# Attention and expert layer: where the loads of the max operands stand in the DMA queue's order

### Which function is being tuned?

```python
def attention(x, W_qkv, b_qkv, W_o, b_o):        # x: (4, 1024, 128), 16 heads of 8
    qkv = (x @ W_qkv.T + b_qkv).reshape(b, t, 3, 16, 8)
    Q, K, V = moveaxis(qkv, 2, 0)                # each to (b, heads, t, 8)
    scores = einsum('bhqd,bhkd->bhqk', Q, K) / sqrt(8)
    attn = softmax(scores + causal, axis=-1)
    return einsum('bhqk,bhkd->bhqd', attn, V).reshape(b, t, 128) @ W_o.T + b_o
x = layernorm(x + attention(x, ...))
x = layernorm(x + expert_layer(x, ...))          # gated MLP and product-key experts
```

### Which lines change?

The sync engine's `group(n)` no longer begins with the load of Qx and Kx for group n+2. That load is a function of its own, and it is issued for group n+3 between the store of the first output half and the store of the row maxima. The wait is the same in kind: all max products of the group that used the half before have been read. The load for group 2 stands ahead of the loop, and the last two groups of the loop's tail have none.

```diff
-                    def group(n, u, last):
-                        if last < 1:
-
-                            sp.wait_ge(mx_read, CPG * (n + 1))
-                            load_parts(sp, Qx[:, u], Kx[:, u], bass.ds(n + 2, 1), xop_loaded[u])
-                        if last < 2:
-
-                            sp.wait_ge(s_ready, SPG * n + ONE)
-                            load_parts(sp, Qa[:, 1 - u], Ka[:, 1 - u], bass.ds(n + 1, 1), sop_loaded[1 - u])
+                    def load_next_max(n, u):
+
+                        sp.wait_ge(mx_read, CPG * (n - 1))
+                        load_parts(sp, Qx[:, u], Kx[:, u], bass.ds(n, 1), xop_loaded[u])
+
+                    def group(n, u, ahead):
+                        sp.wait_ge(s_ready, SPG * n + ONE)
+                        load_parts(sp, Qa[:, 1 - u], Ka[:, 1 - u], bass.ds(n + 1, 1), sop_loaded[1 - u])
                         store_o(n, 0)
-                        if last < 2:
-                            m_rows(n + 1, 1 - u, bass.ds(n + 1, 1))
+                        if ahead:
+                            load_next_max(n + 3, 1 - u)
+                        m_rows(n + 1, 1 - u, bass.ds(n + 1, 1))
                         store_o(n, 1)
 
-                    with sp.Fori(0, GROUPS // 2 - 1) as i:
+                    load_next_max(2, 0)
+                    with sp.Fori(0, GROUPS // 2 - 2) as i:
                         for u in range(2):
-                            group(2 * i + u, u, 0)
-                    group(GROUPS - 2, 0, 1)
+                            group(2 * i + u, u, True)
+                    group(GROUPS - 4, 0, True)
+                    group(GROUPS - 3, 1, False)
+                    group(GROUPS - 2, 0, False)
```

### What did one profiled run look like?

One profiled execution on the slowest core, in us unless ns is written; L12 is line 12 of the kernel. 1 busy time (PEld: TensorE's weight loads), 2 busy tenths in 40 slices (PEclk: granted clock), 3 DMA queues, 4 the chain that ended last, 5 costly groups with the idle time before them and its releaser, 6 DMA issues. The chain is left out here.

```text
span 906.4 us, 17620 instructions
## 1 busy us (share of the span) xinstructions
PE 755.0 (83%) x4345; PEld 330.6 (36%) x4345; DVE 685.1 (76%) x2289; ACT 567.9 (63%) x926; POOL 424.3 (47%) x468
## 2 busy tenths in 40 slices
PE   5758998798899889889889889868787887887865
PEld 3431232232233232223223222133364554554455
DVE  6769997697797787788778788006788888888883
ACT  3530466565666555665556667836797887888872
POOL 8654121121122122112112112236899999999984
PEclk9865799999999999999999999978899999999987
DMA  6756515524532542552462363020001011010000
GB/s 188 220 141 164 107 38 108 120 55 88 129 71 61 130 99 46 116 110 59 91 129 51 81 130 79 33 69 26 24 1 36 0 36 35 1 36 12 1 13 24
DMA packets 58954, 67.05 MB, mean 74 GB/s; under 512 B 15488, under 2 KB 33536, under 8 KB 58880
## 3 DMA queue, kind: packets, MB, share of 16 engines
q1 hardware_dynamic: 53120, 62.35, 29.6%
q10 hardware_dynamic: 5184, 2.36, 0.9%
q0 software_dynamic: 576, 1.57, 0.6%
HBM read 46.73 MB, written 19.53 MB: 73 GB/s over the span
## 5 line engine op out<-in xcount | busy, mean ns | idle before, releaser
L694 ACT ACTIVATE probs<-ps 128x384 f32<-128x384 f32 (+2 forms) x384 | 291.8, 810 | 219.8 <-PE ps L748 179.8
L665 POOL TENSOR_SCALAR_AFFINE_SELECT probs<-probs 128x256 f32<-128x256 f32 x256 | 103.3, 409 | 414.6 <-ACT probs L694 412.4
L716 PE MATMUL ps<-Kx,Qx 128*128 128x512 bf16 (+3 forms) x768 | 236.7, 352 | 56.2 <-DMA Kx<-k_scr 40.9
L804 DVE CUSTOM_DVE_ANT_0 junk<-ps,tri 128x256 bf16<-128x256 f32 (+3 forms) x512 | 229.1, 488 | 41.3 <-PE ps L716 23.5
L748 PE MATMUL ps<-Qa,Ka 128*128 128x512 bf16 (+3 forms) x768 | 191.7, 336 | 4.6 <-ACT probs L694 4.0
L808 DVE TENSOR_REDUCE mx<-ps 128x1 f32<-128x512 f32 x256 | 160.4, 683 | 46.0 <-PE ps L716 45.7
L734 PE MATMUL ps<-probs,Vg 128*9 128x512 f32 (+3 forms) x1536 | 161.1, 493 | 1.0 <-ACT Os L679 0.5
L716 PEld LDWEIGHTS ps<-Kx,Qx 128*128 128x128 bf16 x768 | 70.2, 98 | 246.0 <-DVE mx L804 129.9
L963 POOL TENSOR_TENSOR S<-sim 128x1024 f32<-128x1024 f32 x64 | 120.7, 1910 | 10.3 <-ACT sim L1026 5.3
L1215 DVE SCALAR_TENSOR_TENSOR A<-S,T,ps 128x511 f32<-128x511 f32 x128 | 90.2, 741 | 11.6 <-ACT ps L1037 10.4
L748 PEld LDWEIGHTS ps<-Qa,Ka 128*128 128x128 bf16 x768 | 62.8, 99 | 87.9 <-ACT probs L694 51.8
(11 more groups left out here) (115 smaller groups left out, 874.1 us busy)
## 6 DMA issues: line engine op xcount, KB each, us to landing
Qx<-q_scr SPq DMA_DIRECT2D x48, 192.0 KB
Kx<-k_scr SPq DMA_DIRECT2D x48, 192.0 KB
Qa<-q_scr SPq DMA_DIRECT2D x48, 192.0 KB
Ka<-k_scr SPq DMA_DIRECT2D x48, 192.0 KB
o_scr<-Os SPq DMA_DIRECT2D x32, 256.0 KB, 2.1
q_scr<-qs SPq DMA_DIRECT2D x34, 128.0 KB, 3.0
k_scr<-qs SPq DMA_DIRECT2D x18, 128.0 KB, 3.2
xin<-in_L_attn_x_dram ACTq DMA_DIRECT2D x8, 256.0 KB, 4.0
```

The source lines that it names most:

```text
L665: pool.affine_select(out=diag, in_=diag, compare_op=ALU.is_ge, fill=0.0, base=0, pattern=[[0, 2], [1, P]], channel_multiplier=-1).then_inc ...
L694: act.activation(probs[:, k % 2, hh, 0:width], ps[:, bank:bank + 2, :].rearrange("p a c -> p (a c)")[:, 0:width], ACT.Exp, scale=SM_SCALE) ...
L716: pe.matmul(ps[:, X_BANK + f % X_SLOTS, 0:c1 - c0], Qx[:, u, hh, P * i:P * (i + 1)], Kx[:, u, hh, c0:c1], start=True, stop=True).then_inc( ...
L804: dve.tensor_tensor_reduce(out=junk[:, f % 4, 0:w], in0=src, in1=tri[:, CHUNK - w:CHUNK], scale=1.0, scalar=-BIG, op0=ALU.add, op1=ALU.max ...
```

### How long did it take before?

| | before |
|---|---|
| median of 3 runs | 915.29 us (912.81 to 917.9) |
| profiled execution, own time | 907.97 us |
| profiled execution, span | 906.4 us |
| TensorE busy (matmul) | 755.0 us, 83% |
| VectorE busy | 685.1 us, 76% |
| ScalarE busy | 567.9 us, 63% |
| GpSimd busy | 424.3 us, 47% |
| mean granted TensorE clock | 0.923 |

### What happened to the run time?

Run time went down by 5.8%.

The changed kernel takes 860.1 us (median of four runs, 857.05 to 861.56) against 914.05 us for the kernel before (four runs, 906.65 to 917.9): a ratio of 0.9415, 95% interval 0.9348 to 0.9481, so about 54 us less.

The account below looks back on a forecast made before the run. No single engine was taken as the bound; each attention group stops once for a transfer. From 915.3 us, 43 us of waits came off and 7 and 3 us for late row maxima were added: 882 us, range 870 to 902.

Parts of the forecast that it names:

- The direction and the cause: Attention groups: faster, chance 0.88, because max-operand loads left only after the store at 326.45, their half free long before.
- so I drop the whole wait: 14 groups x 3.1 = 43 us: TensorE's wait for max operands in each attention group: loads sent a whole group ahead remove it, 43 us.
- The Kx row: Profile row of TensorE's waits for the max operands: 40.9 us over 13 waits, 3.1 us each.
- the sum: Forecast total for the kernel: 915.3 - 43 + 7 + 3 = 882 us.
- That the row maxima's store lands about where it did: Row maxima's store, queued behind six max loads: still near 312.9 in the earlier group, perhaps 0 to 1 us later.
- The deduction for row maxima that come late: Next group's first score, spare time almost used: 0.5 us a group, 7 us, plus 3 us once in the first group.
- VectorE as the next limit: Attention groups: VectorE is 76% busy over the span, so TensorE can use an earlier operand.
- The way to a slower kernel: Loads ahead of row maxima drain slower than estimated: rows 5 us later in 14 groups, about 945 us; slower, chance 0.06.

Follow-up runs that it names:

- the kernel whose max loads ran up to the turn: Changed kernel with the max-operand loads put behind the row maxima's store and fetch, still ahead of the second output half's store: 865.07 us, ratio 0.946.

### Why was the prediction wrong?

The direction and the cause were right: TensorE stopped once a group, 40.9 us in 13 waits, for max operands whose half had long been free, and the earlier load ends that. The main cause of the 54 us is this one wait, with what came behind it. With the loads left in their old place but TensorE reading other, older data, so that it waited for none of them, the kernel took 861.4 us against 860.1 us with the change.

The number was wrong: 882 us was forecast, with 870 as the low end, and 860.1 us measured. The step that failed is "so I drop the whole wait: 14 groups x 3.1 = 43 us", which priced a stop of TensorE at its recorded length and put what came behind it at nothing. The row was read rightly but for the count (40.9 us, 13 waits and not 14), and it did go. The runs showed two things beside it:

- **The clock.** Behind 7 of the 13 stops the granted TensorE clock fell to 0.50 for about three microseconds; those groups show about 1.4 us more TensorE time for the same 193 matmuls (28.8 to 29.3 us against 27.4 to 27.7). After the change no group has such a dip. With 12 needless matmuls in the stop, which keep the clock at 1.00 and bring no operand earlier, the kernel before became 12 us (profiled spans) to 19 us (medians) faster. The Trainium skill, "TensorE: Matmul & The Clock Gate", section "Loop structure matters more than you think", warns that a loop that waits long for a transfer before every matmul leaves TensorE cold; the trace agrees for these seven stops, with 0.50 behind one of 3.05 us, and shows six stops without a dip.
- **VectorE's loop.** Before, TensorE waited another 6.7 us in six waits for VectorE, which stood 1.8 to 2.1 us every second group where its loop turns. After the change 1.2 us of such waits are left. The Kx row did not hold this term and the sum had none for it. The rows alone show it: with only the wait for the max operands taken away, 6.5 us of such waits stayed, in 12 waits, and the time was nearly that of the change.

On the two profiled executions the sum closes. The fifteen groups from the first group's first output store to the last group's, before and after (window: us, then busy us and count of TensorE and the others):

```profile
113.84:586.09 472.25, 416.95 (x2841) 135.05 (x2839) 360.34 (x1225) 289.65 (x392) 96.84 (x240) 0.97 0.40 87
113.14:538.97 425.83, 406.52 (x2841) 131.83 (x2839) 357.30 (x1225) 288.57 (x392) 96.49 (x240) 1.00 0.43 96
```

They are 46.4 us shorter: TensorE is busy 10.4 us less for the same 2841 matmuls, at a mean clock of 1.00 instead of 0.97, and idle 36.0 us less (55.3 to 19.3). The waits give 36.3 of idle time: 40.9 for the max operands and 5.5 for VectorE (6.7 - 1.2), less 10.1 for the new wait for the row maxima. The other 2.4 of the spans' 48.8 us (906.4 - 857.6) lie outside these groups. The medians differ by 54 us, more than the profiled pair, because the profiled execution of before was one of its shorter ones: 907.97 us at a mean clock of 0.923. Over its other runs the time went with the clock, 915.8 to 919.2 us at 0.910 to 0.918, and 910.2 and 908.3 us at 0.925 and 0.930. That points to more dips in the usual run; no trace of such a run shows them.

The other steps:

- That the row maxima's store lands about where it did, "perhaps 0 to 1 us later": right. The fetch behind it leaves 10.1 us after the first output store before, and 10.6 us after, on average.
- The deduction for row maxima that come late, 0.5 us a group and 3 us once in the first, 10 us in all: right in sum (10.1 us in 12 waits), and by luck. The waits are 0.8 us each on average and 1.8 at most, and the first group has none, though its fetch left 9.9 us behind the first output store instead of 2.5. Most of it is no cost of the new order: with the old order and the wait taken away, 9.1 us of it appear as well.
- VectorE as the next limit: the forecast saw it had room, which was right for its busy time (25.2 us in groups of 28.9), and passed over the place where it stands idle.
- The way to a slower kernel, the queue draining more slowly behind the loads so that the row maxima come 5 us later than allowed: it did not happen, as the fetch left half a microsecond later. Its price was added up wrongly too: 14 groups x 5 us on top of 882 are 952 us and not 945.

### What carries over to other kernels?

Price a regular stop of TensorE at more than its row: read the granted clock in the microseconds behind it, and compare TensorE's busy time for the same matmuls in groups with and without a dip. When a load is moved to another place on a queue in order, add up what stands ahead of the next urgent transfer; here it was the same set of bytes, and the fetch left only half a microsecond later, but the work that needed it was there first. When the first wait goes, look for the next one: here 27.7 us a group instead of 28.9, and 847.4 us in all, were reached with the loads behind the row maxima and VectorE's loop written out together. Of these two steps alone, the first made the changed kernel 5 us slower and the second 3 us faster.

### What did the runs show of the hardware?

A loop's turn on VectorE, with a body of two groups, was not free: VectorE stood 1.8 to 2.1 us at it in the kernel before and 2.8 to 3.8 us in the kernel whose max loads ran up to the turn (159 to 164 GB/s moved in the four microseconds ahead of one). With the loop written out, VectorE waited 0.4 us at such a place, and for TensorE, and that kernel went from 865.1 to 847.4 us. That the turn has to fetch instructions, and that the loads slow this down, is only argued. The trace of the kernel with the long stops has two packets of the instruction queue within one of them (330.3 to 334.2 us), but it does not say for which engine; no run here separates it. The Trainium skill's "Advanced Engine Details and Errata", section "Control Flow Timing", gives a branch about 51 ns, or 108 ns with a compare; the turn measured here, 1.8 us and more, is far above both.
